# Edge loads over 112 and 15 partitions, a histogram with four buffers, and the order of VectorE's work in the third walk

## The chip, the cores and the metric

One Trainium2 chip, one core. The metric is the device time of one execution in microseconds; the kernel before took 13284.0 us, the median of three runs (13280.8 to 13287.67). The engines are named as in the profile: PE (TensorE), PEld (its weight loads), DVE (VectorE), ACT (ScalarE), POOL (GpSimd) and SP (SyncE, which here only issues DMAs).

## The reference

A graph of 12500 nodes (128 features each) and 212500 directed edges (`src`, `dst`, `edge_weight`), sorted by `dst`. Four graph layers follow one another, each with a residual and a layer norm behind it:

```
x = layernorm(x + two graph convolutions with degree norms, batch norm and leaky relu)   # gathers h[src], sums by dst, twice
x = layernorm(x + relu(segment_sum(edge_weight * (x @ W.T + b)[src], dst)))              # "msg", the third walk
x = layernorm(x + attention by cosine similarity, segment softmax over src)              # "cos"
x = layernorm(x + GAT with four heads, a GRU-like gate and an output matrix)             # "gat"
```

Each gather-and-sum over the edges is one walk, so there are five: conv1, conv2, msg, cos, gat. The degree norms need the number of edges of each node as a source; this is the source histogram.

## The kernel before

**Preparation (`prepare_edges`).** SP loads `src`, `dst` and `edge_weight` into SBUF (L460, L461): partitions 0 to 126 take 1661 edges each in one DMA, partition 127 takes the remaining 1553 in another. Two small loads bring the first `dst` of the next partition (L463, L464). DVE waits for all eight at L516 and then splits the edge ends into high and low parts (L520 to L546). SP meanwhile issues the copies of the edges into a DRAM table by rows of 128 (L468 to L479).

The source histogram then counts edges by (high, low) part. Each partition's 1661 edges are 151 turns of 11 columns. A turn has two halves of 6 and 5 columns (`SG`). For each half DVE makes two one-hot tiles by comparison (L554: `hist_hot_hi`, 98 x 6, and `hist_hot_lo`, 128 x 6), signals `pair_set`, and PE multiplies them column by column into one PSUM bank (L569), then signals `pair_used`. There are two buffers of each kind, one for each half, so DVE refills a half's buffer only when PE has used it in the turn before. The block ends when every engine is done; the rest of the preparation and the node table of the first walk follow.

**A walk (`walk`).** The sorted edges stand in 1760 tiles of 128. A turn has U = 16 tiles, and there are 110 turns. For each tile POOL issues an indirect gather of 128 table rows (L1184) into one of 16 slots; PE multiplies them by a one-hot matrix of the targets (L1275) into a PSUM bank; DVE adds the bank to the sums (L1397). SP loads the records, eight tiles at a time (L1170). `staged_turns` writes out a turn of each engine: a list of (stage, lag), where stage with lag n works in iteration i on tile i - n. For `msg` DVE has

```
[(set_hot, 0), (add, 3)] + [(set_tile_hot, 0)]
```

so that iteration i makes the one-hot matrix of tile i (L1345, `msg_hot`), waits for the product of tile i - 3 and adds it, and then, in seven of the sixteen iterations (`ROUTE_AT["msg"]` = 0, 2, 5, 7, 9, 12, 14), writes a `tile_hot` of 128 x 1760 f16 in two operations of 880 columns each (L1329). PE uses `tile_hot` in the same and the next iteration to route edges into the list that the fourth walk, which goes by source, needs (L1228, four matmuls of 512 columns for each half); ACT makes the other operand (L1418 to L1426). `conv2` does the same with nine routes in a turn. POOL waits, every four tiles, for the product of the tile that last used the slots.

Of the kernel before, what the change touches and what calls it, by code (L numbers as in the profile page):

```python
# [13 lines left out]
P = 128  # L14
# [20 lines left out]
HC = SG[0][1]  # L35
NO_EDGE = NB * P
# [172 lines left out]
def edge_space(sums):  # L209
# [15 lines left out]
    for name in ("hist_hi", "hist_lo"):  # L225
        take("head", name, ST * HC, BF16)
# [155 lines left out]
def prepare_edges(nc, ctx, v):  # L382
# [4 lines left out]
    with ExitStack() as scope:  # L387
# [5 lines left out]
        hist_hi, hist_lo = (space[k].rearrange("p (t c) -> p t c", t=ST) for k in ("hist_hi", "hist_lo"))  # L393
# [57 lines left out]
        hist_hot_hi = [v["sb"](f"hist_hot_hi{g}", [P, NB, HC], BF16, hist_scope) for g in range(2)]  # L451
        hist_hot_lo = [v["sb"](f"hist_hot_lo{g}", [P, P, HC], BF16, hist_scope) for g in range(2)]


        with nc.Block() as block:
            @block.sync
            def _(sp):
                sp.wait_ge(zeroed.handle, zeroed.at(1))
                for to, of in ((ends["src"], v["src"]), (ends["dst"], v["dst"]), (weight.bitcast(I32), v["edge_weight"].bitcast(I32))):
                    sp.dma_start(to[0:P - 1, :], of[0:(P - 1) * EC].rearrange("(p c) -> p c", c=EC)).then_inc(edges_in.handle, 16)  # L460
# [33 lines left out]
            def _(dve):  # L494
# [13 lines left out]
                for padded in (hist_hi, hist_lo):  # L508
                    dve.memset(padded[:, :, SU:], -1.0)
                dve.wait_ge(index_set.handle, index_set.at(3))  # L510
# [6 lines left out]
                dve.wait_ge(edges_in.handle, edges_in.at(128))  # L517
# [3 lines left out]
                dve.tensor_copy(hist_hi[:, :, 0:SU], bits[:, :].rearrange("p (t c) -> p t c", c=SU))  # L521
# [3 lines left out]
                dve.tensor_copy(hist_lo[:, :, 0:SU], bits[:, :].rearrange("p (t c) -> p t c", c=SU))  # L525
# [32 lines left out]
                turns(dve, ST, body)  # L558
# [5 lines left out]
            def _(pe):  # L564
                def body(t, first):
                    for g, (_, n) in enumerate(SG):
                        pe.wait_ge(pair_set.handle, pair_set.at(t * 2 + g + 1))
                        for j in range(n):
                            ins = pe.matmul(bank[0][0:NB, 0:P], hist_hot_hi[g][:, :, j], hist_hot_lo[g][:, :, j],  # L569
                                            start=first and g == 0 and j == 0, stop=True, skip_group_check=True)  # L570
                        ins.then_inc(pair_used.handle, 1)
# [1778 lines left out]
```

## Time and profile before

| | us |
|---|---|
| median of three runs | 13284.0 |
| the profiled execution | 13312.84 |
| its span | 13310.7 |
| edge loads, until DVE's first operation on them | 29 to 129.6 |
| source histogram | 156 to 528 |
| gathers of conv1 | 728 to 2928 |
| gathers of conv2 | 3048 to 5318 |
| gathers of msg | 5533 to 7802 |
| gathers of cos | 8140 to 10360 |
| gathers of gat | 10671 to 12883 |

The profiled execution is 28.8 us longer than the median of the runs. Over the whole span the page gives PE 75% busy, DVE 68%, POOL 64% and ACT 33%. The stages follow each other with little overlap, so a stage is read by itself: the windows give each engine's busy time in it, and the waits what held an engine up. POOL's gathers show as busy for some 0.94 us with about 0.30 us of "issue" between two of them, in which the engine waits for nothing that the profile shows.

### The profile page before, as it was taken

To read this page: it belongs to the slowest core of one execution; us is meant where nothing else is said; L and a number is where in the kernel's file an instruction comes from. 1 tells how busy PE (TensorE), PEld (TensorE's weight loads), DVE (VectorE), ACT (ScalarE), POOL (GpSimd) and SP (SyncE) were. 2 spreads that over 40 slices of the span, in tenths; PEclk is the share of its full clock that TensorE was granted. 3 is DMA by queue.
4 is the path that set the end of the run, shared out by engine and by line. 5 is a ranking of instruction groups with operands and counts; after the bars stand their busy time and mean duration, and the time that the engine had idled before them with its cause. 6 is when DMAs were issued, how large, how long until landed. Compare 5 with 4: busy or idle time off the path is not lost. (4 is left out here: it accounts for less than half of the span.)

```text
span 13310.7 us, 290803 instructions
## 1 busy us (share of the span) xinstructions
PE 9935.7 (75%) x54305; PEld 6371.3 (48%) x54306; DVE 9002.8 (68%) x35800; ACT 4339.4 (33%) x15653; POOL 8536.2 (64%) x8833
## 2 busy tenths in 40 slices
PE   4645555558888898688888855777777588888887
PEld 4423333334444444444444424555555366666666
DVE  5566666666666666666666666777777677777777
ACT  0000000014444444333333312333333156666653
POOL 0067777766777777377777734777777177777750
PEclk9955555559999999799999976888988588888889
DMA  0133333322233233122222211222223234444430
GB/s 22 39 94 80 80 80 80 80 78 81 78 78 78 78 78 76 39 52 52 52 52 52 52 37 41 54 54 54 54 54 52 43 102 108 108 108 107 108 78 19
DMA packets 622431, 903.90 MB, mean 68 GB/s; under 512 B 309405, under 2 KB 448957, under 8 KB 622132
## 3 DMA queue, kind: packets, MB, share of 16 engines
q0 software_dynamic: 367040, 816.32, 24.5%
q1 hardware_dynamic: 255348, 87.11, 2.6%
q8 instruction: 14, 0.23, 0.0%
q14 instruction: 29, 0.24, 0.0%
HBM read 845.50 MB, written 59.83 MB: 68 GB/s over the span
## 5 line engine op out<-in xcount | busy, mean ns | idle before, releaser
L1397 DVE TENSOR_TENSOR sums<-sums,bank 128x128 f32 (+3 forms) x8800 | 2768.0, 315 | 2737.1 <-PE bank L1275 2505.4
L1184 POOL DMA_INDIRECT conv_got<-rows_conv,conv_record x3520 | 3398.2, 965 | 1285.7 <-issue 949.6
L1275 PE MATMUL bank<-conv_got,conv_hot 128*128 128x128 bf16 (+1 forms) x10560 | 1452.2, 261 | 995.2 <-issue 545.7
L1184 POOL DMA_INDIRECT cos_got<-rows_cos,cos_record x1760 | 1666.3, 947 | 813.6 <-issue 498.2
L1184 POOL DMA_INDIRECT msg_got<-rows_msg,msg_record x1760 | 1733.2, 985 | 672.4 <-issue 527.2
L1184 POOL DMA_INDIRECT gat_got<-rows_gat,gat_record x1760 | 1676.2, 952 | 543.0 <-issue 425.4
L1275 PEld LDWEIGHTS bank<-conv_got,conv_hot 128*128 128x128 bf16 x10560 | 770.5, 110 | 1823.3 <-issue 875.6
L1275 PE MATMUL bank<-gat_got,gat_hot 128*128 128x260 f32 x3520 | 1355.4, 472 | 37.5 <-DVE gat_got L1386 6.7
L1248 PE MATMUL bank<-sums,cos_hotT 128*128 x3520 | 948.6, 356 | 385.1 <-ACT cos_hotT L1438 268.6
L1275 PE MATMUL bank<-msg_got,msg_hot 128*128 128x128 f32 x3520 | 850.8, 324 | 303.5 <-DMA msg_got<-rows_msg,msg_record 223.7
L1460 ACT ACTIVATE gat_got<-gat_got 128x64 f32<-128x64 f32 x3520 | 1024.6, 341 | 0.0
L1275 PEld LDWEIGHTS bank<-msg_got,msg_hot 128*128 128x128 f32 x3520 | 524.4, 188 | 887.6 <-DVE sums L1397 864.6
L1248 PEld LDWEIGHTS bank<-sums,cos_hotT 128*128 128x128 f32 x3520 | 611.8, 218 | 696.7 <-issue 684.9
L1438 ACT COPY cos_hotT<-bank 128x128 f32<-128x128 f32 x1760 | 466.7, 265 | 1366.9 <-PE bank L1239 1359.9
L1329 DVE TENSOR_SCALAR sums<-sums 128x880 f16<-128x880 f16 x2200 | 902.4, 452 | 4.0 <-issue 0.3
L1254 PEld LDWEIGHTS bank<-target,gat_hotT 128*128 128x128 f32 x3520 | 753.7, 222 | 311.8 <-issue 183.0
L1424 ACT ACTIVATE conv_lane_hi<-conv_lane_far,sums 128x128 f16<-128x128 f32 x990 | 397.7, 402 | 1290.8 <-PE bank L1228 1274.0
L1424 ACT ACTIVATE msg_lane_hi<-msg_lane_far,sums 128x128 f16<-128x128 f32 x770 | 309.1, 401 | 1506.0 <-PE bank L1228 1491.5
L1239 PE MATMUL bank<-ident,gat_hot 128*128 128x128 f32 x1760 | 611.9, 348 | 250.2 <-DVE gat_hot L1347 245.4
L1275 PE MATMUL bank<-cos_got,cos_hot_w 128*128 128x130 f32 x3520 | 785.3, 310 | 0.7 <-DVE cos_hot_w L1361 0.7
L1275 PEld LDWEIGHTS bank<-gat_got,gat_hot 128*128 128x128 f32 x3520 | 645.1, 227 | 166.1 <-ACT gat_got L1460 135.6
L1652 ACT ACTIVATE norm_dst<-sums 128x98 f32<-128x98 f32 x1 | 0.4, 375 | 2216.9 <-PEq L1156 2216.9
(351 smaller groups left out, 20511.5 us busy)
## 6 DMA issues: line engine op xcount, KB each, us to landing
conv_got<-rows_conv,conv_record POOLq DMA_INDIRECT x3520
msg_got<-rows_msg,msg_record POOLq DMA_INDIRECT x1760
cos_got<-rows_cos,cos_record POOLq DMA_INDIRECT x1760
gat_got<-rows_gat,gat_record POOLq DMA_INDIRECT x1760
rows_gat<-gat_rows_rows SPq DMA_DIRECT2D x98, 130.0 KB, 2.0
rows_conv<-first_part SPq DMA_DIRECT2D x14, 672.0 KB, 4.4
conv_record<-records_dst SPq DMA_DIRECT2D x440, 16.0 KB
rows_cos<-cos_rows_rows SPq DMA_DIRECT2D x98, 65.0 KB, 1.9
```

The costliest lines, as they stand in the source:

```text
L1184: pool.indirect_dma_start(out=got[:, s, 0:width], out_offset=None, in_=rows, in_offset=bass.IndirectOffsetOnAxis(ap=record[s // HU][:, s % ...
L1239: pe.transpose(bank[s % 2][:, 0:P], hot[:, s, :], ident[:, :]).then_inc(hot_turned.handle, 1)
L1248: pe.matmul(bank[2 + s % 2][:, 0:D], hotT[:, s % 8, :], unit[:, bass.ds(b, 1), :], start=True, stop=True).then_inc(target_set.handle, 1)
L1254: pe.matmul(bank[2 + q % 2][:, s % 4 * 8:s % 4 * 8 + 8], hotT[:, s % 8, :], target[:, bass.ds(b, 1), :], start=True, stop=True).then_inc(t ...
L1275: ins = pe.matmul(bank[banks[s % len(banks)]][:, 0:right.shape[-1]], left, right, start=i == 0, stop=i == split - 1, skip_group_check=spli ...
L1329: ins = dve.tensor_scalar(tile_hots[slot_of[k]][:, a:a + KT // 2], space["tiles_h"][:, a:a + KT // 2], tile_of[:, bass.ds(first_column + n ...
L1397: dve.tensor_tensor(row, row, bank[banks[s % len(banks)]][:, 0:row.shape[-1]].unsqueeze(1), ALU.add).then_inc(added.handle, 1)
L1424: act.activation(lane_hi[:, slot_of[k], :], lane_far[:, slot_of[k], :], ACT.Relu, bias=code_hi[:, column], scale=-float(P << LOWBITS)).the ...
L1438: act.copy(hotT[:, s % 8, :], bank[s % 2][:, 0:P]).then_inc(hot_kept.handle, 1)
L1460: ins = act.activation(feat, feat, ACT.Copy, scale=got[:, s, HID + h:HID + h + 1])
L1652: act.activation(norm["dst"][:, :], sums_conv[:, :, D:].rearrange("p b a -> p (b a)"), ACT.Sqrt).then_inc(root_set.handle, 1)
```

## The change

The three loads to 127 partitions are each split in two, of 112 and 15 partitions; the wait is for eleven DMAs instead of eight. The histogram has four buffers of each kind and 76 turns of two former turns; the 152nd, which doesn't exist, is filled with -1, which matches no column. In the walks, `tile_hot` is written by one operation of 1760 columns where the kind is not `conv`, which is in `msg` alone, and DVE's list for `msg` has `add` ahead of `set_hot`.

```diff
+HT = (ST + 1) // 2
...
-        take("head", name, ST * HC, BF16)
+        take("head", name, 2 * HT * HC, BF16)
...
+        hist_hot_hi = [v["sb"](f"hist_hot_hi{q}", [P, NB, HC], BF16, hist_scope) for q in range(4)]
+        hist_hot_lo = [v["sb"](f"hist_hot_lo{q}", [P, P, HC], BF16, hist_scope) for q in range(4)]
...
                 for to, of in ((ends["src"], v["src"]), (ends["dst"], v["dst"]), (weight.bitcast(I32), v["edge_weight"].bitcast(I32))):
-                    sp.dma_start(to[0:P - 1, :], of[0:(P - 1) * EC].rearrange("(p c) -> p c", c=EC)).then_inc(edges_in.handle, 16)
+                    for a, b in ((0, P - 16), (P - 16, P - 1)):
+                        sp.dma_start(to[a:b, :], of[a * EC:b * EC].rearrange("(p c) -> p c", c=EC)).then_inc(edges_in.handle, 16)
...
                 for padded in (hist_hi, hist_lo):
                     dve.memset(padded[:, :, SU:], -1.0)
+                    dve.memset(padded[:, ST:, 0:SU], -1.0)
...
-                dve.wait_ge(edges_in.handle, edges_in.at(128))
+                dve.wait_ge(edges_in.handle, edges_in.at(11 * 16))
...
                 def body(t, first):
-                    for g in range(2):
+                    for q in range(4):
+                        u, g = q // 2, q % 2
                         if not first:
-                            dve.wait_ge(pair_used.handle, pair_used.at(t * 2 + g - 1))
+                            dve.wait_ge(pair_used.handle, pair_used.at(t * 4 + q - 3))
                         for hot, key, size in ((hist_hot_hi, hist_hi, NB), (hist_hot_lo, hist_lo, P)):
-                            ins = dve.tensor_tensor(hot[g][:, :, :], key[:, bass.ds(t, 1), g * HC:(g + 1) * HC].to_broadcast([P, size, HC]),
+                            ins = dve.tensor_tensor(hot[q][:, :, :],
+                                                    key[:, bass.ds(t * 2 + u, 1), g * HC:(g + 1) * HC].to_broadcast([P, size, HC]),
                                                     iota_cols[:, 0:size, :], ALU.is_equal)
                         ins.then_inc(pair_set.handle, 1)
-                turns(dve, ST, body)
+                turns(dve, HT, body)
...
-                    for g, (_, n) in enumerate(SG):
-                        pe.wait_ge(pair_set.handle, pair_set.at(t * 2 + g + 1))
-                        for j in range(n):
+                    for q in range(4):
+                        pe.wait_ge(pair_set.handle, pair_set.at(t * 4 + q + 1))
+                        for j in range(SG[q % 2][1]):
...
-                                for a in (0, KT // 2):
-                                    ins = dve.tensor_scalar(tile_hots[slot_of[k]][:, a:a + KT // 2], space["tiles_h"][:, a:a + KT // 2],
+                                parts = 2 if kind == "conv" else 1
+                                for a in range(0, KT, KT // parts):
+                                    ins = dve.tensor_scalar(tile_hots[slot_of[k]][:, a:a + KT // parts], space["tiles_h"][:, a:a + KT // parts],
                                                             tile_of[:, bass.ds(first_column + n, 1)], None, ALU.is_equal)
...
-                    staged_turns(dve, {"conv": [(set_hot, 0), (add, 3)] + ranking + routing, "msg": [(set_hot, 0), (add, 3)] + routing,
+                    staged_turns(dve, {"conv": [(set_hot, 0), (add, 3)] + ranking + routing, "msg": [(add, 3), (set_hot, 0)] + routing,
```

## Rows read from the trace of the kernel before

**Rows 1.** Windows, two stages: engines' busy us (x instructions), granted clock, DMA share, GB/s.

```profile
156.00:528.00 372.00, 328.48 (x1661) 282.03 (x1661) 269.67 (x606) 0.00 (x0) 0.66 (x1) 1.00 0.00 0
5532.00:7803.00 2271.00, 1972.88 (x9664) 1006.57 (x9665) 1532.71 (x5057) 757.26 (x2306) 1733.15 (x1760) 1.00 0.21 52
```

**Rows 2.** Timeline of the edge loads: start us, us, engine, line, operation, idle before.

```profile
28.94 0.32 SPq L460 DMA_DIRECT2D sums<-in_src_dram  x1
...
33.98 0.15 DVE L516 TENSOR_SCALAR block_edge<-lane_f 128x1 f32<-128x1 f32 x1
...
129.58 1.03 DVE L520 TENSOR_SCALAR sums<-sums 128x1661 int32<-128x1661 int32 x1 [95.45 <-DMA next_end<-in_dst_dram]
```

**Rows 3.** A window inside the edge loads, and an issue to 128 partitions (KB, us to landing).

```profile
59.00:69.00 10.00, 0.00 (x0) 0.00 (x0) 0.00 (x0) 0.00 (x0) 0.00 (x0) 1.00 0.06 26
ih_in<-in_L_gnn_W_ih_dram SPq DMA_DIRECT2D x1, 768.0 KB, 4.7
```

**Rows 4.** The histogram: its matmuls as a group, then timeline.

```profile
L569 PE MATMUL bank<-hist_hot_lo,hist_hot_hi 128*98 128x128 bf16 x1661 | 328.5, 361 | 176.6 <-DVE hist_hot_lo L554 176.6
...
159.51 2.18 PE L569 MATMUL bank<-hist_hot_lo,hist_hot_hi 128*98 128x128 bf16 x11 [0.29 <-DVE hist_hot_lo L554]
...
160.99 0.47 DVE L554 TENSOR_TENSOR hist_hot_hi<-sums,iota_cols 128x588 bf16<-128x588 bf16 x1 [0.69 <-PE bank L569]
161.37 0.55 DVE L554 TENSOR_TENSOR hist_hot_lo<-sums,iota_cols 128x768 bf16<-128x768 bf16 x1
161.84 0.46 DVE L554 TENSOR_TENSOR hist_hot_hi<-sums,iota_cols 128x588 bf16<-128x588 bf16 x1
...
161.98 2.18 PE L569 MATMUL bank<-hist_hot_lo,hist_hot_hi 128*98 128x128 bf16 x11 [0.29 <-DVE hist_hot_lo L554]
...
519.74 0.88 PE L569 MATMUL bank<-hist_hot_lo,hist_hot_hi 128*98 128x128 bf16 x4
```

**Rows 5.** POOL's gathers: msg as a group, then min/median/max ns of msg and conv1.

```profile
L1184 POOL DMA_INDIRECT msg_got<-rows_msg,msg_record x1760 | 1733.2, 985 | 672.4 <-issue 527.2 <-DMA msg_record<-records_dst 144.6 <-PE bank L1275 0.6
...
L1184 POOL DMA_INDIRECT msg_got<-rows_msg,msg_record x1760: 940/945/1169, 5532.6 to 7800.7; - x196
...
L1184 POOL DMA_INDIRECT conv_got<-rows_conv,conv_record x1760: 942/946/971, 728.4 to 2927.4; - x196
```

**Rows 6.** Timeline of the msg walk, DVE, POOL and PE.

```profile
6502.50 0.34 DVE L1345 TENSOR_SCALAR msg_hot<-iota,msg_record 128x128 f32<-128x128 f32 x1
6502.76 0.28 DVE L1397 TENSOR_TENSOR sums<-sums,bank 128x128 f32 x1
...
6504.19 0.87 DVE L1329 TENSOR_SCALAR sums<-sums 128x880 f16<-128x880 f16 x2
6504.28 0.94 POOL L1184 DMA_INDIRECT msg_got<-rows_msg,msg_record  x1 [0.30 <-issue]
...
6507.61 0.29 DVE L1397 TENSOR_TENSOR sums<-sums,bank 128x128 f32 x1 [0.57 <-PE bank L1275]
6507.84 0.81 DVE L1329 TENSOR_SCALAR msg_tile_hot<-sums 128x880 f16<-128x880 f16 x2
6508.03 1.08 POOL L1184 DMA_INDIRECT msg_got<-rows_msg,msg_record  x1 [0.30 <-issue]
6508.25 0.48 PE L1275 MATMUL bank<-msg_got,msg_hot 128*128 128x128 f32 x2
...
6509.41 0.94 POOL L1184 DMA_INDIRECT msg_got<-rows_msg,msg_record  x1 [0.31 <-issue]
6509.56 0.48 PE L1275 MATMUL bank<-msg_got,msg_hot 128*128 128x128 f32 x2
...
6510.66 1.02 POOL L1184 DMA_INDIRECT msg_got<-rows_msg,msg_record  x1 [0.30 <-issue]
6510.96 0.48 PE L1275 MATMUL bank<-msg_got,msg_hot 128*128 128x128 f32 x2 [0.92 <-DMA msg_got<-rows_msg,msg_record]
6511.59 0.29 DVE L1397 TENSOR_TENSOR sums<-sums,bank 128x128 f32 x1
6511.79 0.34 DVE L1345 TENSOR_SCALAR msg_hot<-iota,msg_record 128x128 f32<-128x128 f32 x1
```

More of the change, by code:

```diff
@@ L392, in prepare_edges @@
         bits, weight, hi_dst, lo_dst = (space[k] for k in ("bits", "weight", "hi_dst", "lo_dst"))
-        hist_hi, hist_lo = (space[k].rearrange("p (t c) -> p t c", t=ST) for k in ("hist_hi", "hist_lo"))
+        hist_hi, hist_lo = (space[k].rearrange("p (t c) -> p t c", t=2 * HT) for k in ("hist_hi", "hist_lo"))
         before_h, rest_h, place_diag = (space[k] for k in ("before_h", "rest_h", "place_diag"))
@@ L450, in prepare_edges @@
         iota_cols = v["sb"]("iota_cols", [P, P, HC], BF16, hist_scope)
-        hist_hot_hi = [v["sb"](f"hist_hot_hi{g}", [P, NB, HC], BF16, hist_scope) for g in range(2)]
-        hist_hot_lo = [v["sb"](f"hist_hot_lo{g}", [P, P, HC], BF16, hist_scope) for g in range(2)]
+        hist_hot_hi = [v["sb"](f"hist_hot_hi{q}", [P, NB, HC], BF16, hist_scope) for q in range(4)]
+        hist_hot_lo = [v["sb"](f"hist_hot_lo{q}", [P, P, HC], BF16, hist_scope) for q in range(4)]
         with nc.Block() as block:
@@ L524, in _ @@
                 links.link(dve.tensor_scalar(bits[:, :], ends["src"][:, :], 127, None, ALU.bitwise_and))
-                dve.tensor_copy(hist_lo[:, :, 0:SU], bits[:, :].rearrange("p (t c) -> p t c", c=SU))
+                dve.tensor_copy(hist_lo[:, 0:ST, 0:SU], bits[:, :].rearrange("p (t c) -> p t c", c=SU))
                 links.link(dve.tensor_copy(lane_src[:, :], bits[:, :]))
@@ L565, in body @@
                 def body(t, first):
-                    for g, (_, n) in enumerate(SG):
-                        pe.wait_ge(pair_set.handle, pair_set.at(t * 2 + g + 1))
-                        for j in range(n):
-                            ins = pe.matmul(bank[0][0:NB, 0:P], hist_hot_hi[g][:, :, j], hist_hot_lo[g][:, :, j],
-                                            start=first and g == 0 and j == 0, stop=True, skip_group_check=True)
+                    for q in range(4):
+                        pe.wait_ge(pair_set.handle, pair_set.at(t * 4 + q + 1))
+                        for j in range(SG[q % 2][1]):
+                            ins = pe.matmul(bank[0][0:NB, 0:P], hist_hot_hi[q][:, :, j], hist_hot_lo[q][:, :, j],
+                                            start=first and q == 0 and j == 0, stop=True, skip_group_check=True)
                         ins.then_inc(pair_used.handle, 1)
-                turns(pe, ST, body)
+                turns(pe, HT, body)
         hist_scope.close()
         chain.phase_over(23)
-        pair_set.phase_over(2 * ST)
-        pair_used.phase_over(2 * ST)
+        pair_set.phase_over(4 * HT)
+        pair_used.phase_over(4 * HT)
         def use_src_counts():
```

2 lines of the change are left out of this document (1 added, 1 removed).

## The prediction

> **What bounds the kernel now.** I read the windows by stage first, because the stages hardly overlap: a busy share over the whole span says nothing about one of them. The change touches three stages. In the edge loads DVE sits idle for 95.45 us behind a DMA, with its own earlier work over at 34.1 [rows 2]; the DMA queue is the bound, and in that stretch the engines' share is 0.06 at 26 GB/s, one sixteenth, one of the sixteen at work [rows 3]. In the histogram (372 us, PE, DVE and nothing else [rows 1]) the timeline shows PE and DVE waiting for each other in turns: PE idle 0.29 for `hist_hot_lo`, DVE idle 0.69 for PE's bank [rows 4]. That is a loop through the two buffers, and neither engine is full. In the msg walk I then looked at who never waits for work: POOL. Its 1760 gathers are busy 1733.2 us, its idle time is "issue" and the records at the start, and the wait for PE's products is 0.6 us in all [rows 5]. So the walk lasts as long as POOL does, (0.94 + 0.30) us a gather plus whatever lengthens a gather. PE is busy 1973 of 2271 us and DVE 1533 [rows 1]; both follow POOL.
>
> What lengthens one: msg's gathers have a mean of 985 ns and a median of 945, with a maximum of 1169; conv1's, where DVE writes no `tile_hot`, run from 942 to 971 only [rows 5]. 40 ns on 1760 gathers are 70 us that msg loses to something. The timeline shows what. Where the pair of L1329 starts 0.19 before a gather (6507.84 and 6508.03) it ends 0.62 behind the gather's start, and the gather takes 1.08 instead of 0.94; where it starts 0.25 before (6510.41 and 6510.66) it ends 0.56 behind, and the gather takes 1.02. Both fit one line: the gather is lengthened by the operation's end minus 0.48. Where it starts 0.09 before (6504.19 and 6504.28) the gather isn't lengthened at all and the pair takes 0.87 instead of 0.81: POOL got in between the two operations, some 0.27 behind its own start (0.36 after the first began), and the second had to wait [rows 6]. So POOL needs something that a `tile_hot` operation holds, once in a gather, from about 0.27 on, and a delay to 0.48 is free.
>
> **Edge loads: -90 us.** Three transfers of 844 KB on one engine at 26 GB/s are 97 us; this is the stretch to 129.6 [rows 2, 3]. 112 partitions split evenly over 16 engines: 744 KB in 16 parts at 26 GB/s are 1.8 us. A load of 768 KB to 128 partitions took 4.7 us from issue to landing [rows 3]. SP has eleven issues instead of eight; at 0.32 to some 0.6 us each [rows 2] the last is out at about 35, and it lands near 40. DVE then starts at 40 instead of 129.6: -90. Bounds: DVE's own work ends at 34.1, so at most -95; if the 15 partitions go over one engine, 3 x 100 KB at 26 GB/s are 11.5 us more, -78. The two added memsets stand under the rest of this wait (about 0.3 us of DVE work, 5 us of cover). On SP's queue the pad rows and the copies to the DRAM table move forward with the loads; their readers come only after the histogram. No wait is added.
>
> The trace can't show what 15 partitions do. The Trainium skill, "DMA: Bandwidth & Descriptors", section on why a DMA increments its semaphore by 16, says that the number of engines is the largest number up to 16 that divides the slowest dimension, so that 127 partitions go to one; the trace agrees for 127 (0.06). By that rule 112 use 16 and 15 use 15.
>
> **Histogram: -82 us.** Four matmuls take 0.88 with the last at 0.36: one each 0.173 [rows 4]. The turn before is 2.47 (159.51 to 161.98) for eleven. With four buffers a buffer is refilled four halves later, so that the loop through PE's signal has two turns of slack. The slower engine is then the bound: DVE, 0.85 a half (160.99 to 161.84), 3.4 for four; PE, 22 x 0.173 = 3.8 [rows 4]. PE: 76 x 22 x 0.173 = 289 us instead of 371 (the 372 of the window less 1 before the first matmul), -82. Bounds: -109 were DVE the bound (76 x 3.4 = 258 and 4 for start and end), and 0 if the waits stay. The padded turn is in the 76.
>
> Both savings reach the end in full: nothing else is at work in these stretches, and all that follows waits for the histogram's block to end.
>
> **The third walk: +84 us.** Two edits meet here. PE and DVE aren't bounds, so what counts is where the `tile_hot` operation lies relative to POOL's gathers.
>
> *Where it starts.* A fresh product starts 0.30 behind a gather's start (6510.66 to 6510.96, PE having waited for the DMA) or 0.22 (6508.03 to 6508.25); I take 0.26. The add follows 0.63 later (6510.96 to 6511.59), `tile_hot` 0.23 after the add (6507.61 to 6507.84): 1.12, that is 0.13 before the next gather, 1.25 apart. In the new order `set_hot` comes between, and DVE no longer does it while it waits for PE (idle 0.57 before the add): 0.20 to `msg_hot` (6511.59 to 6511.79) and 0.26 on (6502.50 to 6502.76), 0.46 instead of 0.23. `tile_hot` starts 0.10 *behind* the gather's start [rows 6], still ahead of the 0.27 at which POOL needs its turn.
>
> *How long it holds.* One operation of 1760 columns instead of two has no gap to get in through. Two take 0.81; an operation of 128 columns takes 0.34, so that the further 752 of an 880 cost at least 0.11 and one of 1760 at least 0.58 [rows 6]. Between 0.58 and 0.81 I take 0.70. It ends at 0.80, and the gather is longer by 0.80 - 0.48 = 0.32. DVE itself gets about 0.1 shorter each time, which nobody waits for.
>
> *How often.* A lengthened gather moves the next ones, but the landing follows the gather before: after the 1.08 the product starts only 0.15 behind the next gather (6509.41 to 6509.56), 0.07 to 0.15 less than else [rows 6]. So where the next route comes two iterations later it lies about 0.32 earlier, at -0.22, ends at 0.48 and costs nearly nothing; the third starts fresh. Routes at 0, 2, 5, 7, 9, 12, 14 have two gaps of three; four of the seven are fresh (0, 5, 9, 12). 4 x 0.32 and some 0.04 on the other three are 1.4 us a turn, x 110 = 154, instead of today's 70: +84. Bounds: -70 if nothing is lengthened any more; with all 770 at the long end (0.10 + 0.81 - 0.48 = 0.43) 331 - 70 = +261.
>
> The Trainium skill, "SBUF — State Buffer", section "Who interferes with whom", says that a VectorE operation in a 2-port mode and GpSimd exclude each other, and that whoever issues first has the shared ports for the whole instruction. The trace agrees that the gather is held until the operation ends, but the gather itself is passed at 6504.28 inside its first third: it doesn't hold the ports for its 0.94.
>
> **Sum.** -90 - 82 + 84 = -88. Against the profiled execution 13312.8 - 88 = 13225; that one is 28.8 above the median, and against the median 13284 - 88 = **13196 us**.
>
> **Rivals.** *A, the walk gains.* If a gather that has started keeps `tile_hot` off, an operation that starts 0.10 behind it delays nothing: the 70 us go, -90 - 82 - 70 = -242, 13042 us. For it: at 6504.28 POOL did go first. Against: there the first operation had just ended, and the pair had to wait only for what began after 0.27. By the skill's rule as it stands it would come out this way.
>
> *B, every route is blocked.* If the landing doesn't follow the gather before, no route is spared: 770 x 0.32 = 246, and with an operation of 0.81, 0.43 each, 331, less 70. Net -172 + 176 = +4 to -172 + 261 = +89, that is 13288 to 13373; about 13330 between them. This is the case on the other side: slower by over 0.2% as soon as a route costs more than (172 + 27 + 70) / 770 = 0.35. For it: DVE now always ends later relative to PE. Against: the phases 0.30, 0.22 and 0.15 in rows 6 go down just after a lengthened gather.
>
> *C, the histogram keeps its turn.* If 2.47 is set by PE's waits and not by the buffers, only the loads and the walk count: -6, 13278, no change. Against it: DVE's idle 0.69 ends with PE's bank, in every turn alike.
>
> **Chances.** Forecast 0.62 (own range 13140 to 13245: the walk between +30 and +130), A 0.22, B 0.07, C 0.05; 0.04 for something else, such as a granted clock below the 1.00 of this walk [rows 1] with PE then the bound. No change is what lies within 0.2% (27 us), about what a measurement of this kernel can tell. Faster: forecast and A, 0.85; same: C, part of B and the rest, 0.09; slower 0.06. Range 13040 to 13290.
>
> **What would show it.** Right: DVE's L520 starts near 40 us; L569 lasts 289 us with DVE waiting for PE only a little; msg's gathers have a mean near 1032 ns with a maximum near 1300, lengthened mostly in four of the sixteen slots, and conv2's are as before. Wrong: a mean at 945 (A) or over 1080 (B), a histogram turn that isn't 3.8, or POOL in msg waiting for PE's bank.

## The result

The changed kernel takes 13096.31 us, the median of four runs (13094.02 to 13117.45), where the kernel before takes 13282.4 beside it: a ratio of 0.9864 with a 95% interval of 0.985 to 0.9877. The forecast was 13196. That is 186 us gained instead of 88. Both sign and range held, but the third walk, which was to lose 84 us, gained 47. The traced execution is the longest of the four (13117.45, the others 13094 to 13098), and that of the kernel before is 28.8 us above its median, so the spans below differ by 195 us and the medians by 186.

| | before | after | difference | forecast |
|---|---|---|---|---|
| span of the profiled execution | 13310.7 | 13115.3 | -195.4 | -88 |
| first gather of conv1 starts at | 728.4 | 558.1 | -170.3 | -172 |
| of it: DVE's first operation on the edges starts at | 129.58 | 41.52 | -88.1 | -90 |
| of it: the rest, the histogram | | | -82.2 | -82 |
| msg, first to last gather | 2268.1 | 2221.5 | -46.6 | +84 |
| conv2's last gather to msg's first | 215.7 | 225.0 | +9.3 | 0 |
| conv1, conv2, cos and gat, first to last gather | 8898.3 | 8910.9 | +12.6 | 0 |

The loads first. The window has the same columns as [rows 1], the timeline those of [rows 2]; both are of the kernel after.

```profile
29.00:40.00 11.00, 0.00 (x0) 0.00 (x0) 3.27 (x12) 0.00 (x0) 0.00 (x0) 1.00 0.97 239
```

```profile
27.92 0.88 SPq L462 DMA_DIRECT2D sums<-in_src_dram  x2
...
31.75 0.26 SPq L466 DMA_DIRECT2D next_end<-in_dst_dram  x1
...
32.98 0.15 DVE L519 TENSOR_SCALAR block_edge<-lane_f 128x1 f32<-128x1 f32 x1
41.52 1.03 DVE L523 TENSOR_SCALAR sums<-sums 128x1661 int32<-128x1661 int32 x1 [8.38 <-DMA next_end<-in_dst_dram]
```

The engines' share is 0.97 at 239 GB/s where [rows 3] had 0.06 at 26, and DVE's wait for the loads has gone from 95.45 us [rows 2] to 8.38. SP's last issue to `next_end` is at 31.75, and the engines stay at a share of 0.9 and more until 40: what DVE waits for now is the moving of the data, not the issues. The histogram answers in its window (67 to 361 us, as [rows 1]), in its matmuls as a group and in a stretch of its timeline (as [rows 4]):

```profile
67.00:361.00 294.00, 291.59 (x1672) 291.28 (x1672) 270.86 (x613) 0.00 (x0) 0.66 (x1) 1.00 0.00 0
```

```profile
L574 PE MATMUL bank<-hist_hot_lo,hist_hot_hi 128*98 128x128 bf16 x1672 | 291.6, 353 | 47.1 <-DVE hist_hot_lo L558 47.1
```

```profile
99.74 4.54 PE L574 MATMUL bank<-hist_hot_lo,hist_hot_hi 128*98 128x128 bf16 x25
...
100.07 0.46 DVE L558 TENSOR_TENSOR hist_hot_hi<-sums,iota_cols 128x588 bf16<-128x588 bf16 x1
100.45 0.55 DVE L558 TENSOR_TENSOR hist_hot_lo<-sums,iota_cols 128x768 bf16<-128x768 bf16 x1
101.14 0.47 DVE L558 TENSOR_TENSOR hist_hot_hi<-sums,iota_cols 128x588 bf16<-128x588 bf16 x1
```

PE is busy 291.59 of 294 us and runs 25 matmuls on end. DVE needs 0.93 us for its two operations of a half (100.07 to 101.00) and starts the next at 101.14: it waits for PE, and PE no longer for it. (The 47.1 us lie ahead of the first matmul.) Last the msg walk: its window, its gathers as a group, then their shortest, median and longest ns, the lines that answer to [rows 1] and [rows 5].

```profile
5383.00:7606.00 2223.00, 1974.64 (x9660) 1006.56 (x9661) 1418.53 (x4285) 757.34 (x2306) 1686.11 (x1760) 1.00 0.19 54
```

```profile
L1189 POOL DMA_INDIRECT msg_got<-rows_msg,msg_record x1760 | 1686.3, 958 | 683.3 <-issue 535.7 <-DMA msg_record<-records_dst 147.3 <-PE bank L1280 0.3
```

```profile
L1189 POOL DMA_INDIRECT msg_got<-rows_msg,msg_record x1760: 941/947/1420, 5383.6 to 7605.0; - x196
```

POOL's time is again the walk's. Its idle time between the first and the last gather is what it was (536.3 us, before 536.0; the group's 683.3 instead of 672.4 has a longer wait ahead of the first gather in it), and the gathers' mean went from 985 ns to 958. 1733.2 - 1686.3 = 46.9 us is the whole of the walk's gain. A stretch of the timeline, to be read against [rows 6]:

```profile
6413.07 0.29 DVE L1403 TENSOR_TENSOR sums<-sums,bank 128x128 f32 x1 [0.69 <-PE bank L1280]
6413.27 0.34 DVE L1351 TENSOR_SCALAR msg_hot<-iota,msg_record 128x128 f32<-128x128 f32 x1
6413.50 0.94 POOL L1189 DMA_INDIRECT msg_got<-rows_msg,msg_record  x1 [0.30 <-issue]
6413.53 0.67 DVE L1335 TENSOR_SCALAR msg_tile_hot<-sums 128x1760 f16<-128x1760 f16 x1
```

`tile_hot` starts 0.03 us behind the gather's start and lasts 0.67, much as forecast (0.10 and 0.70), and the gather takes 0.94, not 1.26. Over the 763 such operations of the walk's inner part the start lies between -0.06 and 0.18 for nine in ten, with a median of 0.02. But the same operation can cost more than the forecast had. At 5416.80, early in this walk, it starts 0.09 *before* the gather:

```profile
5416.80 0.67 DVE L1335 TENSOR_SCALAR sums<-sums 128x1760 f16<-128x1760 f16 x1
5416.89 1.40 POOL L1189 DMA_INDIRECT msg_got<-rows_msg,msg_record  x1 [0.30 <-issue]
```

Only 23 of the 1760 gathers take over 1.2 us. So the mechanism of the forecast was wrong in the walk, though its place and its operation were right, and the experiments were made to find what holds a gather and when.

### The profile page after: what moved, and what is told of

It reads as the page before. It is cut to its first block and busy times, and to the rows that moved or that the text cites. A ratio compares the mean times of both kernels' runs of the same rounds, so it can differ in the third digit from the quotient of the medians.

```text
span 13115.3 us, 289839 instructions
## 1 busy us (share of the span) xinstructions
PE 9902.8 (76%) x54316; PEld 6373.1 (49%) x54317; DVE 8903.0 (68%) x35036; ACT 4342.1 (33%) x15653; POOL 8504.1 (65%) x8833
## 5 line engine op out<-in xcount | busy, mean ns | idle before, releaser
L1189 POOL DMA_INDIRECT msg_got<-rows_msg,msg_record x1760 | 1686.3, 958 | 683.3 <-issue 535.7
L1335 DVE TENSOR_SCALAR sums<-sums 128x880 f16<-128x880 f16 (+1 forms) x1760 | 838.8, 509 | 4.1 <-issue 0.3
```

Of the source, the lines that this page charges most:

```text
L1189: pool.indirect_dma_start(out=got[:, s, 0:width], out_offset=None, in_=rows, in_offset=bass.IndirectOffsetOnAxis(ap=record[s // HU][:, s % ...
L1335: ins = dve.tensor_scalar(tile_hots[slot_of[k]][:, a:a + KT // parts], space["tiles_h"][:, a:a + KT // parts], tile_of[:, bass.ds(first_co ...
```

## The experiments

Each ratio is to the kernel before on the same chip, whose median went from 13282 to 13325 us from one batch of runs to another; so kernels of different rounds are compared by ratio, or by the gathers in their own traces. "After" stands in two rows, the second one beside the third batch. Executions of one program differ too: head_only's traced one took 13137.5 us and its other three 13166 to 13172, msg4_old's 13093.6 and 13116 to 13123. The us column is the median; the gathers are those of the traced one.

| kernel | us | ratio, 95% | conv2: mean gather | msg: mean gather | msg: first to last |
|---|---|---|---|---|---|
| before | 13282.4 | 1 | 0.985 | 0.985 | 2268.1 |
| after | 13096.3 | 0.9864, 0.985 to 0.9877 | 0.989 | 0.958 | 2221.5 |
| edges_only | 13234.0 | 0.9935, 0.9918 to 0.9951 | | 0.986 | |
| head_only | 13167.2 | 0.9885, 0.9868 to 0.9901 | 0.979 | 0.985 | 2267.9 |
| order_alone | 13122.0 | 0.9851, 0.9834 to 0.9867 | | 0.960 | 2225.6 |
| merge_alone | 13257.3 | 0.9952, 0.9936 to 0.9969 | | 1.039 | 2363.6 |
| hist_only | 13238.0 | 0.9949, 0.9933 to 0.9966 | 0.981 | 0.986 | 2270.3 |
| conv2_order | 13072.3 | 0.9828, 0.9811 to 0.9844 | 0.960 | 0.965 | 2233.2 |
| conv2_both | 13195.4 | 0.992, 0.9903 to 0.9936 | 1.035 | 0.963 | 2228.9 |
| hot_halves | 13152.1 | 0.9887, 0.9871 to 0.9904 | 0.983 | 0.986 | 2271.1 |
| after_again | 13109.1 | 0.9853, 0.9837 to 0.987 | 0.982 | 0.963 | 2229.9 |
| conv4 | 13049.7 | 0.9808, 0.9792 to 0.9825 | 0.953 | 0.965 | 2234.0 |
| hot_pair | 13083.6 | 0.9833, 0.9817 to 0.985 | 0.983 | 0.948 | 2203.5 |
| best | 13046.5 | 0.9807, 0.979 to 0.9823 | 0.961 | 0.948 | 2203.7 |
| msg4_old | 13116.3 | 0.9845, 0.9829 to 0.9862 | 0.981 | 0.958 | 2220.4 |
| four_and_pair | 13051.4 | 0.9795, 0.9778 to 0.9811 | 0.956 | 0.950 | 2207.6 |

### The parts alone

*edges_only*: the kernel before with the loads split, nothing else.

> The kernel before with the three loads split into 112 and 15 partitions, and nothing else. If the split is worth what the trace after shows (DVE's first operation on the edges at 41.5 us instead of 129.6), the time falls by 88 us, some 0.66%, and the histogram keeps its 372 us. If part of those 88 us came from the histogram's new buffers or from the changed layout of the SBUF, less than 80.

The first gather starts at 639.9 instead of 728.4: -88.5. The medians differ by 87.7 us.

*hist_only*: the kernel before with the four buffers, nothing else.

> The kernel before with the histogram's four buffers alone. Both theories of the walk say the same here: the loads and the msg walk stay as in the kernel before. The histogram's turn of eleven goes from 2.47 to 1.90 us, so the first gather starts about 81 us earlier (728 to 647) and the kernel takes before - 80, a ratio near 0.994. What the run is to tell: in the kernels that had this part together with others, the stretch between conv2's last gather and msg's first was 9 us longer than before. If the histogram's code alone does it, that gap is 225 here; if it comes from the loads, it is 216.

The first gather starts at 647.8, -80.6, but the medians differ by 63 us (a ratio of 0.9949), not by 80. The stretch between conv2 and msg is 225.4 us, so 9 of the missing 17 us come with the histogram's code and not with the loads; the rest is within the interval, which is 22 us to either side.

*head_only*: the changed kernel with both edits of the walk undone.

```diff
-                                parts = 2 if kind == "conv" else 1
+                                parts = 2
...
-"msg": [(add, 3), (set_hot, 0)] + routing,
+"msg": [(set_hot, 0), (add, 3)] + routing,
```

> The changed kernel with the third walk as before (set_hot first, tile_hot in two operations). The two edits ahead of the walks then stand alone: -170 us against the kernel before, 13112. The msg gathers should be back at a mean of 985 ns and 2268 us from first to last, so that the walk's edits are worth the rest, about 47 us. Rival: the walk's gain comes from something ahead of it (layout, phase at the start of the walk); then msg stays near 958 ns here too, and the time near 13096.

*order_alone*: the changed kernel with `parts = 2` everywhere, so that msg has the new order and the two operations.

> The changed kernel with tile_hot still in two operations of 880 columns, add ahead of set_hot. Theory M (POOL needs the shared ports once in a gather, at its very start, and only an operation that began more than 0.10 us before the gather's start can hold it up): the pair starts about 0.03 behind the gather's start as in the changed kernel, too late to hold it, so msg's mean is 955 to 962 ns and the time equals the changed kernel's within 10 us. Theory G (the prediction's: POOL needs its turn at 0.27, and gets in between the two halves): the first half is over at 0.40, the gather is lengthened by little, mean 950 to 990. G gives much more than M only without the gap, so this run tells of the order's worth: with M all of the 47 us belong to the order and the merging brings nothing.

*merge_alone*: the changed kernel with msg's old order, so that it has the one operation of 1760 columns alone.

> The changed kernel with set_hot ahead of add, tile_hot in one operation of 1760 columns. It then starts 0.13 to 0.17 before a gather, as in the kernel before. Theory M: it began before the gather's start, so it holds the gather up. By the line of the kernel before (the operation's end minus 0.48) it ends at 0.50 to 0.54, and the gather loses 0.02 to 0.06: msg's mean 950 to 965 ns. By the two gathers of the changed kernel that met such an operation at -0.09 and -0.07 (1.40 and 1.42 us) a gather loses 0.4: mean 1050 to 1120 ns, and the walk is 120 to 240 us longer than in the changed kernel. Theory G: ends at 0.50, nearly nothing lost, mean about 950.

head_only took 154.5 us less than the kernel before beside it, where 170 were expected. The order alone brings msg from 2267.9 to 2225.6 us (-42.3; the medians of the two kernels differ by 45.3). The merged operation alone brings it to 2363.6 (+95.7), and 388 of its gathers take over 1.2 us; its mean of 1.039 is a little under the 1.05 to 1.12 expected. Both together are at 2221.5. So all of the walk's gain is the order's, and merging is worth about nothing where the order has moved the operation, and is dear where it hasn't. Here are three gathers of merge_alone's timeline, of DVE and POOL:

```profile
6470.76 0.68 DVE L1335 TENSOR_SCALAR sums<-sums 128x1760 f16<-128x1760 f16 x1
6470.96 1.30 POOL L1189 DMA_INDIRECT msg_got<-rows_msg,msg_record  x1 [0.30 <-issue]
...
6782.02 0.68 DVE L1335 TENSOR_SCALAR sums<-sums 128x1760 f16<-128x1760 f16 x1
6782.22 1.31 POOL L1189 DMA_INDIRECT msg_got<-rows_msg,msg_record  x1 [0.30 <-issue]
...
7221.30 0.74 DVE L1335 TENSOR_SCALAR sums<-sums 128x1760 f16<-128x1760 f16 x1
7221.39 0.94 POOL L1189 DMA_INDIRECT msg_got<-rows_msg,msg_record  x1 [0.30 <-issue]
```

In the first two `tile_hot` starts 0.20 before the gather and ends 0.48 behind its start, and the gather is longer by 0.36. In the third it starts 0.09 before, the gather is as short as any, and it is `tile_hot` that takes 0.74 instead of 0.68. Between the two kinds nothing lies: going through the walk's gathers in order of this distance, all from -0.135 to -0.100 are held (1.36 to 1.40 us), at -0.098 there are both kinds (1.398 and 0.943), and from -0.097 to -0.045 none is held. So in this walk the gather needs its turn 0.10 *before* its recorded start. The pairs of the kernel before have the jump at the same place, but it isn't the same everywhere: in the changed kernel it is at -0.07 (14 of its held gathers, that of 5416.80 among them, have `tile_hot` start after -0.10), in hot_halves at -0.055. Why it moves is open. A `tile_hot` that runs at that moment holds the gather until its end, which is then longer by that end less 0.127 (0.48 - 0.13 = 0.35 here); one that comes later waits itself, by some hundredths, and then costs nothing.

In the kernel before, the first half of the pair ends 0.45 behind its own start, since an operation of 880 columns lasts that long; at a distance of 0.19, as at 6508.03 [rows 6], this gives 0.45 - 0.19 - 0.127 = 0.13, and 0.14 is what the row shows.

`msg_hot`, the operation of 128 columns, obeys the same line with a jump of its own. Here are two gathers of order_alone, DVE and POOL:

```profile
5909.56 0.34 DVE L1351 TENSOR_SCALAR msg_hot<-iota,msg_record 128x128 f32<-128x128 f32 x1
5909.71 1.01 POOL L1189 DMA_INDIRECT msg_got<-rows_msg,msg_record  x1 [0.30 <-issue]
...
6473.72 0.40 DVE L1351 TENSOR_SCALAR msg_hot<-iota,msg_record 128x128 f32<-128x128 f32 x1
6473.86 0.94 POOL L1189 DMA_INDIRECT msg_got<-rows_msg,msg_record  x1 [0.30 <-issue]
```

The first starts 0.149 before the gather and takes its usual 0.34, and the gather is longer by 0.06 (0.34 - 0.149 - 0.127). The second starts 0.143 before; it is itself lengthened to 0.40, and the gather isn't.

### Where this points: conv2

*conv2_order*: the changed kernel, conv2 with `add` first too.

```diff
-{"conv": [(set_hot, 0), (add, 3)] + ranking + routing,
+{"conv": ([(set_hot, 0), (add, 3)] if ranks else [(add, 3), (set_hot, 0)]) + ranking + routing,
```

> The changed kernel with add first in conv2 as well, tile_hot there still in two operations. My theory (a gather is held only by a VectorE operation of the tile_hot or msg_hot kind that is running 0.10 us before the gather's recorded start, until that operation's end, and is lengthened by that end less 0.127 us): conv_hot moves between add and tile_hot and puts the first half some 0.17 us later, its median phase from -0.19 to about -0.02. The 505 gathers that are held now by 0.12 us in the mean go down to 100 to 200, those whose phase was -0.42 to -0.28. conv2's mean gather goes from 0.989 to 0.955 to 0.970 and the kernel to 35 to 60 us less than the changed one, about 13050, ratio to before 0.982. The rival (the forecast's: what counts is an operation running 0.27 us behind the gather's start, and a pair is passed between its halves): the second half then starts at +0.34, the first ends at 0.43, and nothing is won or conv2 gets a little longer: 13090 to 13120.

*conv2_both*: conv2_order with `parts = 1` everywhere.

> The same as conv2_order, with tile_hot in conv2 in one operation of 1760 columns as well. My theory: an operation that starts at or behind the gather's start costs nothing whatever its length, so against conv2_order only those that still start before -0.10 matter; they hold a gather for up to 0.45 instead of up to 0.22 us, and from phases down to -0.55 on. With 100 to 200 of these: 10 to 40 us more than conv2_order, about level with the changed kernel or some 20 us below it, 13060 to 13100. The rival that a merged operation is cheaper for VectorE and therefore helps: below conv2_order. The forecast's theory (held from 0.27 on, 0.32 us for a fresh one): conv2 gains 990 x 0.2 and more, over 13250.

conv2_order did as the theory says: conv2's mean 0.960, 2224.9 us instead of after's 2275.9 (2263.3 in after_again). conv2_both did not. It was to lose 10 to 40 us against conv2_order and lost 123. Its `tile_hot` starts with a median of -0.08, but a quarter of them before -0.25, and 301 gathers take over 1.2 us. Part of the loss had no place in the theory: operations that start 0.2 to 0.45 *behind* the gather's start, and gathers of 0.99 to 1.24 with them.

### The second moment

*hot_halves*: the changed kernel with msg's one-hot matrix made in two operations, which puts `tile_hot` later.

```diff
-                            ins = dve.tensor_scalar(hot[:, s, :], iota[:, :], word(s, 1), word(s, 2), ALU.is_equal, ALU.mult)
+                            for a in (0, P // 2):
+                                ins = dve.tensor_scalar(hot[:, s, a:a + P // 2], iota[:, a:a + P // 2], word(s, 1), word(s, 2), ALU.is_equal, ALU.mult)
```

> The changed kernel with msg_hot of the third walk written in two operations of 64 columns instead of one of 128. It puts tile_hot (one operation of 1760 columns, 0.67 us long) some 0.15 to 0.20 us later, from a median of 0.02 to about 0.2 us behind the gather's start. My theory: it stays free, since it starts behind the gather's start, and the short msg_hot operations hold less: msg's mean gather goes from 0.958 to 0.948 to 0.955, the kernel 0 to 15 us below the changed one. The rival (the forecast's: the gather is held by what runs 0.27 us behind its start, until 0.48 is left): a gather with tile_hot would take 0.94 + 0.2 + 0.67 - 0.48 = 1.33 us, 770 x 0.39 = 300 us more. A second rival, that VectorE becomes the bound with 16 more operations a turn: gathers of the usual length, with gaps between them longer than 0.30 us.

Neither came. msg's mean is 0.986, 0.03 over the changed kernel's, where mine had it 0.005 lower and the forecast's theory a gather of 1.33 us with every `tile_hot`. The idle time of POOL is unchanged, so VectorE isn't the bound. The timeline, DVE and POOL:

```profile
6466.58 0.94 POOL L1189 DMA_INDIRECT msg_got<-rows_msg,msg_record  x1 [0.30 <-issue]
6466.73 0.67 DVE L1335 TENSOR_SCALAR sums<-sums 128x1760 f16<-128x1760 f16 x1
...
6938.39 1.16 POOL L1189 DMA_INDIRECT msg_got<-rows_msg,msg_record  x1 [0.30 <-issue]
...
6938.76 0.67 DVE L1335 TENSOR_SCALAR sums<-sums 128x1760 f16<-128x1760 f16 x1
...
7151.34 1.06 POOL L1189 DMA_INDIRECT msg_got<-rows_msg,msg_record  x1 [0.30 <-issue]
...
7151.61 0.68 DVE L1335 TENSOR_SCALAR msg_tile_hot<-sums 128x1760 f16<-128x1760 f16 x1
```

`tile_hot` ends 0.82, 1.04 and 0.95 behind the gather's start, and the gather is longer by 0, 0.22 and 0.12: its end less 0.825. So there is a second moment. An operation that starts between 0.15 and 0.48 behind the gather's start is in time for it and holds it; one that starts between 0.50 and 0.70 is lengthened until it ends as if it had started at 0.70 (0.83 us instead of 0.67 at 0.555, in merge_alone). What starts behind the first moment and before 0.15 has ended by then and is free. The changed order had put nearly all operations into that window of some 0.22 us, and in hot_halves most start behind it. The second moment was tested next, together with what follows for conv2.

*after_again*: the changed kernel, unaltered.

> The changed kernel once more, unaltered, on the chip of the three that follow, so that they stand beside it. Both theories: ratio 0.985 to 0.988, the msg walk's mean gather at 0.958 and conv2's at 0.989, within 0.003. If the base length of a gather (0.945 or 0.947 to 0.949 us in different kernels) belongs to the execution and not to the code, it may differ here from the first profile by up to 0.004 us, 7 us a walk.

*conv4*: the changed kernel with `parts = 4 if kind == "conv" else 1`, in the old order of conv2.

> The changed kernel with conv2's tile_hot in four operations of 440 columns instead of two of 880, in the old order. My theory, as the runs so far leave it: a gather is lengthened by the operation that is running 0.10 us before its start, by that operation's end less 0.127 us, and by one that starts up to 0.48 us behind it and ends after 0.82, by that end less 0.82; what lies between is free. An operation of 440 columns should last 0.34 us (0.67 for 1760 and 0.45 for 880 go down by 0.11 for each halving of 880), so it can hold a gather's start by 0.11 at most and its second moment not at all. The four stand at 0.25 us from each other, so about four in ten of the 990 hit the bad 0.11 us, with half of the most: 990 x 0.4 x 0.06 = 24 us instead of 76. conv2's mean gather 0.958 to 0.968, the kernel 35 to 55 us below the changed one. Rival one, that the halves are held by the length of the whole write: conv2 as it is or longer, since the write gets 0.2 us longer. Rival two, that VectorE (1506 of 2210 us busy now) becomes the bound: gathers of usual length and waits for PE's bank on POOL.

*hot_pair*: hot_halves with `parts = 2` everywhere.

> hot_halves with tile_hot of the third walk in two operations of 880 columns again. It is the test of the second moment. My theory: the first half starts 0.15 to 0.37 us behind the gather's start and ends at 0.60 to 0.82, before 0.825; the second starts at 0.52 or later and waits itself until 0.70. Nothing is held: msg's mean gather goes from 0.986 to 0.946 to 0.952, the kernel to 10 to 20 us below the changed one and 50 below hot_halves. The rival (the pair is still at work when a single operation of 1760 columns would be, to 0.9 and later, and holds the gather as that did): mean 0.985 to 1.00, as hot_halves.

*best*: hot_pair with conv2_order's order.

> hot_pair's msg walk with conv2's order turned as in conv2_order, tile_hot in two operations everywhere. My theory: the two gains add. conv2 at 0.960 as in conv2_order, 40 to 50 us below the changed kernel, msg at 0.946 to 0.952, 10 to 20 us more: 13030 to 13045 where the changed kernel is at 13096, ratio to before 0.980 to 0.982. The rival (a walk's phases depend on where its code lies, so that a gain in one kernel needn't be there in another): conv2 or msg away from these means by over 0.01 us, 18 us a walk.

after_again has conv2 at 0.982 and msg at 0.963, where the first profile of the same program has 0.989 and 0.958: more apart than expected, since a walk's phases differ from one execution to the next, and so what a walk loses is known to some 10 us. The other three came out as the theory has it, and by more than those 10 us. Two gained more than expected: conv4 59 us against after_again where 35 to 55 were expected, with a mean of 0.953 under the 0.958 to 0.968, and hot_pair 25.5 where 10 to 20 were. conv4's conv2 takes 2212.8 us where after_again's takes 2263.3. The price of the four operations stands in the groups (busy us, mean ns); it is paid by DVE, which has the time. The first row is conv4's, the second the changed kernel's:

```profile
L1335 DVE TENSOR_SCALAR sums<-sums 128x440 f16<-128x440 f16 x2640 | 773.0, 354 | 4.0 <-issue 0.3
```

```profile
L1335 DVE TENSOR_SCALAR sums<-sums 128x880 f16<-128x880 f16 x1320 | 541.5, 453 | 4.1 <-issue 0.3
```

And hot_pair's msg walk is nearly free of it. Here is its timeline, DVE and POOL:

```profile
6465.07 0.94 POOL L1189 DMA_INDIRECT msg_got<-rows_msg,msg_record  x1 [0.30 <-issue]
...
6465.44 0.80 DVE L1335 TENSOR_SCALAR sums<-sums 128x880 f16<-128x880 f16 x2
...
6468.82 0.94 POOL L1189 DMA_INDIRECT msg_got<-rows_msg,msg_record  x1 [0.30 <-issue]
6469.01 0.96 DVE L1335 TENSOR_SCALAR msg_tile_hot<-sums 128x880 f16<-128x880 f16 x2
```

At 6465.44 the pair starts 0.37 behind the gather and ends, as a pair, at 1.17, later than the operation of 6938.76 with its 1.04, and the gather takes 0.94, since each half by itself is either over in time or starts too late to hold anything. At 6469.01 it is the pair that is lengthened, to 0.96. hot_halves and hot_pair differ in this alone, and by 67.6 us in the walk.

### Is it the order?

Every kernel so far with a shorter msg walk had the new order. *msg4_old* has the old one, with `tile_hot` in four operations: `parts = 2 if kind == "conv" else 4`.

> The changed kernel with the third walk's old order (set_hot, then add) and its tile_hot in four operations of 440 columns. My theory (only what runs at a gather's start or ends after 0.82 behind it counts, and an operation of 440 columns is too short for either, but for 0.11 us at the most): msg's mean gather 0.951 to 0.962, about the 0.958 to 0.963 of the changed kernel, although the order is the old one; 13090 to 13115, within 15 us of the changed kernel. The rival (the order itself is what gains, since VectorE works through its turn later): 0.98 to 0.99 as in head_only, 13140 to 13165.

*four_and_pair* is hot_pair with `parts = 4 if kind == "conv" else 2`, in conv2's old order.

> conv4's conv2 (four operations, old order) with hot_pair's msg walk (msg_hot in two operations of 64 columns, tile_hot in two of 880, add first). My theory: the two add, conv2 0.953, msg 0.948: 13049.7 - 30 = 13015 to 13025, ratio to before 0.978 to 0.979. The rival (phases or code lengths of one walk change the other, or the table loop before msg takes its 9 us more): up to 13050.

msg4_old's walk takes 2220.4 us with a mean of 0.958: the changed kernel's, in the old order. So the order isn't what gains; it is one way to keep a long operation off the two moments, and short operations are another. four_and_pair has the lowest ratio of all, 0.9795, though not the 0.978 to 0.979 expected: some 30 us below conv4 were expected, and by the ratios it is 17, with intervals of 0.0017 or 22 us on each. Its traced execution has conv1 gathers at 0.948 where conv4 has 0.945, which is 5 us in each walk and hides a part. By the intervals best, conv4 and four_and_pair can't be told apart; each is better than the changed kernel.

### How far the rule carries

I counted the two losses over all gathers of a walk from each trace: DVE's TENSOR_SCALAR operations alone, the end less 0.127 where one starts before -0.10, the end less 0.825 where one starts between -0.10 and 0.48, the larger of the two for each gather. The next column is the same with the first limit at -0.145 for the operations of 128 and 64 columns, as the rows of order_alone have it. Against them stands what the gathers took over the walk's median (0.944 to 0.949).

| walk | us by the rule | limit -0.145 for short ones | measured |
|---|---|---|---|
| msg of before | 78 | 72 | 70 |
| msg of head_only | 77 | 72 | 66 |
| msg of merge_alone | 168 | 163 | 162 |
| msg of hot_halves | 85 | 71 | 70 |
| msg of after | 21 | 15 | 20 |
| msg of after_again | 61 | 33 | 27 |
| msg of msg4_old | 28 | 25 | 24 |
| msg of order_alone | 49 | 25 | 24 |
| msg of hot_pair | 25 | 6 | 7 |
| conv2 of before | 70 | 70 | 69 |
| conv2 of conv4 | 11 | 11 | 13 |
| conv2 of conv2_order | 18 | 18 | 25 |
| conv2 of conv2_both | 134 | 134 | 157 |

With one limit for all, the rule gives twice and more of what after_again, order_alone and hot_pair lose, and that it meets the changed kernel's own 20 is in part luck, since after_again is the same program. The excess isn't the pairs': what the rule puts down to `tile_hot` in these msg walks, long or halved, is met within 2 us. It is `msg_hot`, which the rule lets hold a gather from starts where it waits itself. With its own limit the large losses are met within 15%. What is missing in conv2_both (24 us) and conv2_order (8) are gathers that a `tile_hot` holds though it starts between -0.10 and -0.07, since the jump lies later there. The limits were read from these same traces; no run was made to test them.

That of VectorE's work TENSOR_SCALAR counts and TENSOR_TENSOR doesn't is shown by conv1 of the kernel before, whose gathers all lie between 942 and 971 ns [rows 5] and which runs this beside them:

```profile
1497.17 1.22 DVE L1341 TENSOR_TENSOR conv_hot<-conv_record,bank 128x1024 bf16<-128x1024 f32 x1
...
1497.18 0.95 POOL L1184 DMA_INDIRECT conv_got<-rows_conv,conv_record  x1 [0.30 <-issue]
```

A comparison of two tensors of 1.22 us covers the whole gather, which takes 0.95. All 220 of its kind run across the second moment. For the first moment it is the last walk, gat, that shows it: in 197 of its gathers the `add` of 128 x 260 starts over 0.15 before them and ends over 0.17 behind their start, and their mean is the usual length within 1 ns. Both kinds have one of their inputs in PSUM (`bank`). The Trainium skill, "SBUF — State Buffer", section "Who interferes with whom", makes that difference: `tensor_scalar` can run in a 2-port mode and then contends with GpSimd, `tensor_tensor` has no such mode and contends only with both inputs in SBUF, and in a 2-port mode whoever issues first has the shared pair for the whole instruction. The rows agree with the first two and with VectorE's side of the third. They don't bear out GpSimd's side: `tile_hot` at 6413.53 starts inside a gather and takes its usual 0.67. What POOL does at either of its two moments no run here shows.

## Why the prediction was right and wrong

*The loads: right in the time, not in how it is made up.* 41.5 us instead of 40. The forecast had transfers of 1.8 us each, over before the next issue, the last issue at about 35 and 5 us to land. In the trace the issues are out by 32 and the engines are at work without a break from 30 to 40: three loads of 844 KB at 239 GB/s are 10.6 us. With a share near 1 that is 15 GB/s an engine, not the 26 taken from one engine alone, so the sum came out by luck in part. The 15 partitions were not one transfer over one engine; with a share of 0.97 over the stretch and a start at 41.5 that bound (-78) is out.

*The histogram: right.* 291.6 us for PE instead of 289, DVE waiting for it, -82 (-80.6 alone in hist_only). Rival C is out.

*Where `tile_hot` comes to lie, and how long it is: right enough.* 0.02 instead of 0.10, 0.67 instead of 0.70.

*What that costs: wrong, and this step failed:* "So POOL needs something that a `tile_hot` operation holds, once in a gather, from about 0.27 on, and a delay to 0.48 is free." The rows it rests on are all right. But a pair was read as one operation. The gather of 6504.28 [rows 6] can be read in two ways: POOL's turn comes 0.10 before it, and the first half, 0.09 before it, is too late to hold it; or the turn comes 0.27 behind, between the end of the first half and the start of the second. How much a held gather is lengthened can be told in two ways too, by "the pair's end less 0.48" or by "the first half's end less 0.127": 0.81 - 0.48 is 0.33, and 0.45 - 0.127 is 0.32. The pairs at such distances can't part the two; merge_alone could, and did. So could single operations that were in the trace before:

```profile
5872.39 0.34 DVE L1345 TENSOR_SCALAR msg_hot<-iota,msg_record 128x128 f32<-128x128 f32 x1
5872.54 1.00 POOL L1184 DMA_INDIRECT msg_got<-rows_msg,msg_record  x1 [0.30 <-issue]
```

`msg_hot` alone starts 0.15 before this gather and ends 0.19 behind its start, long before the 0.27 and the 0.48 of the forecast, and the gather takes 1.00 instead of 0.945. 103 gathers of that walk have a `msg_hot` that starts 0.144 to 0.214 before them and no `tile_hot` near; each takes 0.944 and that operation's end less 0.127, within 9 ns. By the right reading an operation 0.02 to 0.10 behind the start is free, by the wrong one it costs 0.32. That is the whole of the difference: four routes in seven at 0.32 and 0.04 on the others, 154 us forecast, against 20 measured.

*Rival A* had the outcome, and for it that at 6504.28 POOL went first. Its reason was only half right: a gather that has started doesn't keep `tile_hot` off, which runs inside it in its usual 0.67 (6413.53); it is only too late to hold it. It was given 0.22 on the ground that the first operation had just ended there. It hadn't: it started in time to wait, and the pair's 0.87 instead of 0.81 was the first half waiting for POOL (0.51 instead of 0.45, to 6504.70), not the second. Its -242 stand against -195.4 in the span; the 47 us between are 23 in msg (the 20 that are left and a usual length of 947 ns instead of 945), the 9.3 ahead of msg, the 12.6 of the other walks and 2 of the head.

*What was not foreseen:* the 9.3 us. They are in the table loop ahead of msg, where DVE's waits for nothing shown come to 21.2 us in 47 in the changed kernel and 11.3 in 46 in conv4. Every kernel of the study with the same code for DVE ahead of that loop has the same value, 225 or 215 (before, edges_only, conv2_both, conv4 and four_and_pair have 215). So it goes by the code ahead of it; what about it matters stays open, as no run was made for it.

The time of 13096 lies in the range of 13040 to 13290 only because A's end was taken into it; the likeliest case's own range, 13140 to 13245, misses it.

## What to carry to other kernels

Where an engine's instruction is lengthened by another engine's, list single instructions by the distance of their starts, and look for the place where the lengthening jumps: that is where it takes its turn. Distances taken from a group of back-to-back operations can't tell its first end from its last, so look for single operations in the same trace, or take one apart, before a mechanism is built on them. And where VectorE's `tensor_scalar` operations of 0.45 us run beside GpSimd's gathers, try shorter ones first: four of 440 columns for two of 880 gained in the old order of both walks (50 us in conv2, 47 in msg, for some 0.35 us more of VectorE's time for each `tile_hot`), while a change of order gains only for as long as the phase holds.

## What was not expected of the hardware

- In these traces a gather of 0.944 us on POOL is held by a `tensor_scalar` at two moments only: 0.05 to 0.15 us before its recorded start, by walk and operation, and between 0.48 and 0.70 behind it. For an operation of 0.67 us in a period of 1.25 the free window is from the first moment to 0.15. One that starts between 0.50 and 0.70 waits itself; one that starts later ends too late for the next gather and holds that.
- The jump is sharp: in merge_alone an operation of 1760 columns that starts at -0.100 lengthens the gather by 0.45 us, and one at -0.097 costs nothing (1.397 and 0.947 us).
- The usual length of a gather isn't constant: conv1's mean is 0.9479 us in the changed kernel's first profile and 0.9458 in after_again, the same program, which is 4 us in each walk. It changes between executions or chips, and isn't the code's.
